# Splitting layer 1's weights ahead of the first chunk's tiles, the dense rows behind layer 1, and loading the first tiles in four parts

### Which function is being tuned?

```python
e = jnp.stack([tbl_0[ids[:, 0]], ..., tbl_38[ids[:, 38]]], axis=1)      # 512 x 39 x 16
h = e
for i, S in enumerate([128, 128, 128]):
    Wr = Ws[i].reshape(39, Fk, S)                # Fk: 39 at first, then 64
    out = relu(einsum('bfd,bgd,fgs->bsd', e, h, Wr) + bs[i][None, :, None])
    h, direct = (out[:, :64], out[:, 64:])       # the last layer: direct = out
    outs.append(direct)
z = sum(concatenate(outs, axis=1), axis=-1)      # 512 x 256
h = concatenate([z, dense_ctx], axis=1)
h = maximum(h @ W_top1 + b_top1, 0)
h = maximum(h @ W_top2 + b_top2, 0)
y = h @ W_top3
```

### Which lines change?

Three edits. ACT makes the high parts of layer 1's weights before it issues the copies of chunk 0's scratch, and DVE makes their low parts before the products of the prologue; layer 2's are made where all were before. DVE's two low parts of the dense rows (for the tower) move from ahead of layer 1 to behind layer 1's products in chunk 0's iteration. The last of the three loads of a chunk's first 7 tiles, 3 tiles long, becomes one of 2 tiles and one of 1, in all chunks, each with its semaphore; the products of tiles 4, 5 and of tile 6, which are separate already, wait for the one that they need.

```diff
-PARTS0 = [(0, 2), (2, 4), (4, TILES0)]
+PARTS0 = [(0, 2), (2, 4), (4, 6), (6, TILES0)]
...
+        HIGHS1 = sum(layer == 1 for layer, *_ in split_list) + 2
...
+            def split_low(layer):
+                highs = HIGHS1 if layer == 2 else 0
+                for of, q, m in split_list:
+                    if of == layer:
+                        highs += 1
+                        dve.wait_ge(w_hi_ready, highs)
+                        nc.vector.tensor_tensor(w_lo[:, q:q + m, :], to_split[:, q:q + m, :],
+                                                w_hi[:, q:q + m, :].bitcast(F32), ALU.subtract).then_inc(w_lo_ready, 1)
+                q = split_tiles[layer, LAST_TILE]
+                dve.wait_ge(w_hi_ready, highs + 2)
+                for high_part, low_part, half in ((w_hi, w_lo, slice(0, HALF)), (w_lo, w_hi, slice(HALF, 128))):
+                    nc.vector.tensor_tensor(low_part[half, q, :], to_split[half, q, :],
+                                            high_part[half, q, :].bitcast(F32), ALU.subtract).then_inc(w_lo_ready, 1)
+
+            def split_dense():
+                dve.wait_ge(dense_high, 2)
+                for parts, raw, at in ((dense_parts, dense_raw, DENSE_AT[1]), (wt1_parts, wt1_raw, DENSE_AT[2])):
+                    low_rows = slice(at, at + DIM)
+                    nc.vector.tensor_tensor(parts[low_rows, :], raw[low_rows, :], parts[low_rows, :].bitcast(F32),
+                                            ALU.subtract).then_inc(dense_ready, 1)
...
             def iteration(c, run=None, first=False):
...
+                    if first and g == N1:
+                        split_dense()
                     product(c, g, run)
...
+            split_low(1)
             for g in LAYER0:
                 product(Chunk(0), g, PROLOGUE)
-            for n, (layer, q, m) in enumerate(split_list):
...
+            split_low(2)
             iteration(Chunk(0), first=True)
...
+            def split_high(layer):
+                act.wait_ge(w_loaded[layer], W_LOADS)
+                for of, q, m in split_list:
+                    if of == layer:
+                        nc.scalar.activation(w_hi[:, q:q + m, :], to_split[:, q:q + m, :], ACT.Copy)\
+                            .then_inc(w_hi_ready, 1)
+                q = split_tiles[layer, LAST_TILE]
+                for high_part, half in ((w_hi, slice(0, HALF)), (w_lo, slice(HALF, 128))):
+                    nc.scalar.activation(high_part[half, q, :], to_split[half, q, :], ACT.Copy).then_inc(w_hi_ready, 1)
...
+            split_high(1)
             for p, (g0, g1) in enumerate(GATHERED):
                 act.wait_ge(scratch_written[p], 16)
                 act.dma_start(*repeated(0, PER * g0, min(PER * g1, FIELDS))).then_inc(first_copied, 16)
...
             place_same(0)
-            act.wait_ge(w0_summed, 1)
-            for n, (layer, q, m) in enumerate(split_list):
...
+            split_high(2)
             act.wait_ge(dense_loaded, 16 * 6)
```

### Where does the old version spend its time?

The page is one execution under the profiler, slowest core; times in us unless marked ns, Lnnn a source line. Parts: engine busy times, 40 slices in busy tenths (PEclk is TensorE's granted clock), DMA queues, the critical chain, the costliest instruction groups (busy, mean ns, idle before and its releaser), DMA issues.

```text
span 631.8 us, 7657 instructions
## 1 busy us (share of the span) xinstructions
PE 593.2 (94%) x2034; PEld 382.1 (60%) x2034; DVE 569.3 (90%) x542; ACT 341.5 (54%) x401; POOL 493.9 (78%) x310
## 2 busy tenths in 40 slices
PE   0449999999999999999999999999999999999997
PEld 0117575766657575756667575757666575757654
DVE  1189899999999999999999999999999999999641
ACT  0345563737465664738375565647374556647331
POOL 6628898989889898989888898989898898839150
PEclk9988999999999999999999999999999999999999
DMA  7583674545464655626364656645363656540000
GB/s 234 147 278 126 206 236 138 172 121 187 137 214 158 208 165 177 195 88 199 100 228 138 207 166 196 169 146 175 111 204 122 206 166 208 165 175 25 1 0 0
DMA packets 77609, 99.41 MB, mean 157 GB/s; under 512 B 28560, under 2 KB 31922, under 8 KB 77468
## 3 DMA queue, kind: packets, MB, share of 16 engines
q1 hardware_dynamic: 69468, 92.96, 45.1%
q10 hardware_dynamic: 3008, 5.03, 2.4%
q0 software_dynamic: 5120, 1.29, 1.8%
HBM read 97.96 MB, written 5.47 MB: 164 GB/s over the span
## 4 chain that ended last, share of the span: by engine, by line
PE 92%; DMA 3%; DVE 2%; issue 1%; POOL 1%; ACTq 0%; ACT 0%; SPq 0%; POOLq 0%; DVEq 0%
PE acc L783 88%; DMA x_tiles<-x_scratch 1%; DMA gathered_x<-table_dram,rows 1%; DMA x_scratch<-gathered_x 1%; DVE w_lo L579 1%; PE acc L804 1%; PE h L804 1%; DVE z L517 0%; POOL gathered_x L443 0%; POOL z_lo L452 0%; ACTq L723 0%; DMA x_scratch<-x_scratch 0%; PE acc L812 0%; PE h L855 0%; PE h L798 0%
## 5 line engine op out<-in xcount | busy, mean ns | idle before, releaser
L452 POOL TENSOR_TENSOR z_lo<-z,z_hi 128x1024 fp32r<-128x1024 f32 x144 | 341.4, 2401 | 69.2 <-ACT z_hi L625 66.6
L517 DVE TENSOR_TENSOR z<-x_tiles,h 128x1024 f32<-128x1024 f32 (+2 forms) x288 | 325.3, 1184 | 39.0 <-DMA x_tiles<-x_scratch 21.2
L783 PE MATMUL acc<-z,w_raw 128*128 128x512 f32 (+1 forms) x544 | 242.8, 595 | 1.0 <-DVE z L517 1.0
L625 ACT ACTIVATE z_hi<-z 128x1024 fp32r<-128x1024 f32 x144 | 152.4, 1060 | 145.9 <-DVE z L517 137.5
L783 PE MATMUL acc<-z_hi,w_lo 128*128 128x512 f32 x480 | 209.8, 437 | 8.2 <-POOL z_lo L452 8.2
L443 POOL DMA_INDIRECT gathered_x<-table_dram,rows x160 | 151.6, 948 | 50.2 <-issue 49.2
L783 PE MATMUL acc<-z_lo,w_hi 128*128 128x512 f32 x480 | 190.2, 396 | 0.0
L783 PE MATMUL acc<-z_hi,w_hi 128*128 128x512 f32 x448 | 177.6, 397 | 0.0
L783 PEld LDWEIGHTS acc<-z,w_raw 128*128 128x128 f32 (+1 forms) x544 | 103.7, 191 | 114.1 <-issue 103.4
L517 DVE TENSOR_TENSOR z_psum<-x_tiles,h 128x1024 f32<-128x1024 f32 x96 | 117.3, 1222 | 0.5
L783 PEld LDWEIGHTS acc<-z_hi,w_lo 128*128 128x128 f32 x480 | 90.5, 188 | 41.8 <-issue 20.9
(11 more groups left out here) (60 smaller groups left out, 83.1 us busy)
## 6 DMA issues: line engine op xcount, KB each, us to landing
x_tiles<-x_scratch SPq DMA_DIRECT2D x64, 512.0 KB, 5.0
x_tiles<-x_scratch SPq DMA_DIRECT2D x32, 1024.0 KB, 5.3
x_tiles<-x_scratch SPq DMA_DIRECT2D x16, 768.0 KB, 7.6
x_tiles<-x_scratch SPq DMA_DIRECT2D x32, 128.0 KB, 6.8
x_same_in<-x_scratch SPq DMA_DIRECT2D x47, 78.0 KB
x_scratch<-x_scratch SPq DMA_DIRECT2D x15, 234.0 KB
gathered_x<-table_dram,rows POOLq DMA_INDIRECT x160, 2.3
x_tiles<-w_split_dram ACTq DMA_DIRECT2D x1, 1152.0 KB, 5.5
```

Of the source, the lines that this page charges most:

```text
L452: nc.gpsimd.tensor_tensor(z_lo[0:k, q, 0:n, :], z[0:k, s, 0:n, :], z_hi[0:k, q, 0:n, :].bitcast(F32), ALU.subtract)\
L517: nc.vector.tensor_tensor(to, in0, h.unsqueeze(1).broadcast_to([k, n, COLS]), ALU.mult).then_inc(z_ready, 1)
L625: nc.scalar.activation(z_hi[0:k, q, 0:n, :], of, ACT.Copy)\
L783: final = nc.tensor.matmul(acc[:, :], w, of, start=(first and t == j and u == 0), stop=(last and t == j + n - 1 and u == len(parts) - 1))
```

### What were the times without the change?

| | |
|---|---|
| time, median of 3 runs | 634.02 us (633.02 to 636.07) |
| the profiled execution: its own time, its span | 633.59 us, 631.8 us |
| PE (TensorE matmul) busy | 593.2 us, 94% of the span |
| DVE, POOL, ACT busy | 569.3, 493.9, 341.5 us |
| all that PE waited for, by matmul line | L885 24.7 us; L783 8.2 us (for POOL z_lo) and 1.0 us (for DVE z); L804 0.8 us |
| mean granted TensorE clock | 0.992 |

### What did the forecast say?

Bound, where the change acts, by a serial chain from chunk 0's last tiles through DVE's products and splits to layer 1's first z; 3.7 + 0.5 + 0.8 = 5.0 us saved gives 629.0 us, range 626.8 to 631.2.

### What happened to the run time?

Run time went down by 0.75%.

| | before | after |
|---|---|---|
| time, median of 13 runs each | 634.19 us (632.41 to 636.07) | 629.68 us (628.15 to 631.91) |
| ratio | | 0.9925, 95% interval 0.9911 to 0.9940 |
| the profiled execution: its time, its span | 633.59, 631.8 us | 630.62, 628.8 us |
| PE waits for z_lo ahead of layer 1 | 8.2 us | 4.6 us |

The change makes the kernel faster by 0.75%, 3.8 to 5.6 us by the interval.

A forecast was written before the change was run, and what follows sets the result against it.

The forecast's parts named there:

- the chain: Ahead of layer 1's first z in chunk 0: eleven weight splits and two dense splits leave DVE's chain, worth 3.7 us.
- the fourth load: Prologue: tiles 4 and 5 are multiplied before tile 6 lands, TensorE's layer 0 ends 0 to 1 us sooner, taken as 0.5.
- the clock: TensorE around layer 1's start: gap of about 4 us instead of 8.2, less half-clock work behind it, 0 to 2 us, taken 0.8.
- The cap by h: Layer 1's first z also needs h, whose relus end at 39.13 us, so DVE's start gains 3.7 us, not 4.9.
- A start moved ahead reaches the end whole: Behind layer 1's start TensorE hardly waits again, so an earlier start should shorten the whole time by its full size.
- The way to a loss: Early splits delay chunk 0's gathers and copies, layer 1's later tiles aren't there yet; gain eaten, 636 us; chance slower 0.02.

### Why was the prediction right?

The forecast was 629.0 us, 5.0 us faster, as 3.7 us from the chain, 0.5 us from the fourth load and 0.8 us from the clock. The time is 629.68 us, 4.5 us faster. The main cause is the one it named, but the sum came out near the measured one with two small terms that no trace of the whole change shows; that it lies within 0.5 us is in part luck.

- **Main cause: layer 1's weight splits left the chain between TensorE's layer 0 and layer 1 in chunk 0. Right, and rightly sized.** From the start of h's relus to layer 1's first matmul it was 9.93 us and is 6.33, 3.6 us less (forecast 3.7). With the weights split early alone, the kernel took 630.61 us against 634.86, 4.2 us less; the same distance in its trace was 6.41 us, so 3.5 of the 3.6 us are this part's.
- **The cap by h. Right.** Layer 1's first z = tile * h needs DVE and the relus of h. DVE's removed work is 4.9 us, and the forecast took only the 3.7 us after which h would be the later of the two. After the change DVE waits 1.37 us for h. The 1.4 us of the dense rows are worth 1.3 us alone (633.55 against 634.86 us) and nothing visible on top of the early weights (0.08 us in the traces, 0.9923 against 0.9933 in the ratios), since h is ready no sooner.
- **A start moved ahead reaches the end whole. Right for this size.** In seven traces of six kernels, the span less the first matmul of layer 1 less half of the time worked at 1.2 GHz is 581.6 to 582.0 us, whatever starts when. That accounts for the two profiled executions: last tiles 0.46 us later, chain 3.6 us shorter, half clock 0.3 us longer, rest 0.1 us shorter, 3.0 us together.
- **The fourth load, 0.5 us. Not shown on top of the rest.** It was to let tiles 4 and 5 be multiplied while tile 6 was still on its way. Alone it made the kernel faster by 1.4 us (ratio 0.9978, 0.9965 to 0.9991), where tiles 4 and 5 landed 1.46 us before tile 6. In three traces with the whole change's four loads they landed 0.6 to 1.0 us before it, less than the 1.2 us of their product, and no sooner than all three tiles land with three loads (33.4 to 34.2 us); the products ran back to back. With three loads in place of four the kernel was as fast (0.9923 against 0.9925), but the intervals would hide up to about 1.5 us.
- **The clock, 0.8 us. Not in the traces, in part in the timed runs.** TensorE stood still for 8.2 us ahead of layer 1 and then worked at 1.2 GHz, half its clock, for a while; the term was to come from a shorter such stretch behind a gap of 4 us. The gap did shrink, to 4.6 us, but the clock fell to 1.2 GHz in it all the same, and TensorE worked 5.3 and 4.6 us at that clock in two traces of the whole change, 4.7 us in the one before. By the traces the term is near 0. The Trainium skill, "TensorE: Matmul & The Clock Gate", section "What's actually happening", says that how many matmuls run at 1.2 GHz differs between runs of one kernel; the two traces of the whole change agree (5.3 and 4.6 us). The mean granted clock of the timed runs says more than two traces. Both of these have 0.995, but nine of the 19 timed runs of the whole change have 0.997, and of 34 runs of the kernel before none is over 0.995. The nine take 629.2 us on average, the eight with 0.995 take 630.6; with the two other kernels with early weights and two filling matmuls it is 629.5 us (14 runs) against 630.4 (12). An estimate from this is 0.4 to 0.7 us for the average run (0.9 us times 14 of 31, 1.4 us times nine of 19). These runs differ in more than the clock. With the gap filled by five more matmuls, which keeps the clock full, the median fell by 0.9 us (629.11 against 630.02, with overlapping intervals).
- **The way to a loss. Neither half came.** The forecast saw a loss if the early splits held up chunk 0's copies, or if layer 1's tiles weren't there when DVE needed them sooner. The early splits didn't hold up the copies of chunk 0: TensorE's first filling matmul (its result is unused), which waits for the last copy, started at 24.0 to 24.3 us in four traces with early splits and at 24.1 to 24.7 in three without; only a trace of the whole change with seven filling matmuls behind layer 0 instead of two has it later, at 25.2 us. And DVE waited for no tile of layer 1, though it needed them 3 us sooner.

What stays open: the chain gives 3.6 us, the medians say 4.5 (3.8 to 5.6). The 0.4 to 0.7 us of the clock would bring most of the rest, but that is an estimate. The landing of the tiles varies by a us or more between executions and the fourth load may help in some; single traces can't tell.

### What carries over to other kernels?

Before adding up what leaves one engine's queue, look for the second input of the operation that it frees: here 4.9 us left DVE, and 3.6 came through, because h was ready only 3.7 us sooner than DVE had been. One-time preparation belongs into an idle stretch ahead of the data that opens the chain, not behind it. In a kernel whose matmul engine never waits afterwards, such a startup saving stays whole up to the slack of the feeding engines. Seven filling matmuls instead of two kept TensorE at full clock, where it had lost 2.3 to 2.6 us, and layer 1 of chunk 0 became 2.0 to 2.3 us shorter; but 0.95 us came back behind it, with a wait for z_lo (0.62 us) that there had never been, and the median fell by only 0.9 us (629.11 against 630.02, with overlapping intervals). And before a term is called absent from one or two traces, look at the mean granted clock of all timed runs: here both profiled runs of the changed kernel were among those with the lower clock.

### What did the runs show of the hardware?

DVE's longest early operation with two SBUF inputs held a gather back until it ended. In six of eight traces the sum of w0 and its mirror (DVE, 1.09 us) started first, and the gather that was issued meanwhile took 1.33 to 1.79 us instead of 0.94; it ended 0.81 to 0.82 us after the sum each time. In the kernel before:

```profile
8.87 1.09 DVE L573 TENSOR_TENSOR w_raw<-w_raw,mirror 117x896 f32<-117x896 f32 x1 [5.94 <-DMA bias<-b_dram]
...
9.31 1.47 POOL L443 DMA_INDIRECT gathered_x<-table_dram,rows  x1 [0.30 <-issue]
```

The other way round it is less strict. In the other two traces the gather started 0.02 or 0.08 us ahead of the sum and took 0.94, and the sum took its 1.09 to 1.11 us all the same, inside and past the gather. In the kernel after:

```profile
9.24 0.94 POOL L444 DMA_INDIRECT gathered_x<-table_dram,rows  x1 [0.30 <-issue]
9.32 1.09 DVE L597 TENSOR_TENSOR w_raw<-w_raw,mirror 117x896 f32<-117x896 f32 x1 [6.40 <-DMA bias<-b_dram]
```

A gather can hold DVE back as well: in the kernel after the last gather of chunk 0 is under way when DVE's half split starts, and the split takes 0.60 us instead of 0.28:

```profile
15.64 1.01 POOL L444 DMA_INDIRECT gathered_x<-table_dram,rows  x1 [0.30 <-issue]
...
16.11 0.60 DVE L557 TENSOR_TENSOR w_lo<-x_tiles,w_hi 64x128 fp32r<-64x128 f32 x1
...
37.73 0.28 DVE L557 TENSOR_TENSOR w_lo<-x_tiles,w_hi 64x128 fp32r<-64x128 f32 x1
```

The Trainium skill, "SBUF — State Buffer", section "SBUF: two separate sides", calls the port pair that these two engines share an exclusive lock, held by whoever starts first for the whole instruction. The sum ahead of the gather and the half split behind one agree; the sum that started 0.08 us into a gather and still took 1.09 us doesn't, so a gather doesn't hold the pair for its whole time. The effect on the gathers of the small early splits was small: in the kernel after two gathers took 1.11 and 1.01 us instead of 0.94.

The second finding is that two traces of one kernel, the whole change, differ by 0.7 us in the time that TensorE works at 1.2 GHz behind the same gap of 4.6 us, and that three kernels with that gap, give or take 0.1 us, lost between 1.6 and 2.6 us to it.

The third is when a load counts as landed. Each tile load reports in 16 parts, and the product waits for the last. In the whole change 15 parts of the load of tiles 4 and 5 had come by 32.24 us and the last at 34.09; in its repetition by 32.49 and at 33.49; with the four loads alone by 32.39 and at 32.40, and of the four traces with this load that is the one in which tiles 4 and 5 were multiplied well ahead of tile 6. So in these traces a late last part, and not the size of the load, set when the product could start; what made it late, no run shows.
